# Chunks of 14 columns in place of 28 in the attention passes of a graph layer

### Which function is being tuned?

```python
def _gat_layer(x, src, dst, W, a_src, a_dst, b, n):
    h = x @ W
    al = h @ a_src
    ar = h @ a_dst
    logit = jax.nn.leaky_relu(al[src] + ar[dst], SLOPE)
    alpha = _segment_softmax(logit, dst, n)
    out = jax.ops.segment_sum(alpha[:, None] * h[src], dst, num_segments=n)
    return out + b
...
for _ in range(4):
    x = _gat_layer(x, src, dst, W_std, a_src_std, a_dst_std, b_std, n)
    x = jax.nn.gelu(x, approximate=False)
xcat = jnp.concatenate([in_x, x], axis=1)
return _gat_layer(xcat, src, dst, W_skip, a_src_skip, a_dst_skip, b_skip, n)
```

### Which lines change?

`edges` gets its own `K` and `LOOPS`, which hide the global ones (28 and 14). For kind "gat" a chunk has 14 columns and the loop 28 iterations of two chunks; the other kinds keep 28 and 14. All tiles, transfers and instructions of the pass that are sized by `K` are half as wide and run twice as often. The number of gathers stays the same.

```diff
@@ -582,6 +582,7 @@
     TW = table.shape[1]
     v0 = TW - D if kind != "gat" else 0
     k0 = TW - 2 * D
+    K, LOOPS = (14, 28) if kind == "gat" else (28, 14)
     spread = {"gat": g.d_b1, "dot": g.d_b64, "multi": g.d_b96 if update else g.d_b64}[kind]
     BW = spread.shape[1]
     seed0 = D + 1 if kind == "gat" else 0
```

### What did one profiled run look like?

The page is one execution under the profiler, slowest core; times in us unless marked ns, Lnnn a source line. Parts: engine busy times, 40 slices in busy tenths (PEclk is TensorE's granted clock), DMA queues, the critical chain, the costliest instruction groups (busy, mean ns, idle before and its releaser), DMA issues. The chain is left out here.

```text
span 13901.2 us, 54540 instructions
## 1 busy us (share of the span) xinstructions
PE 1867.7 (13%) x8861; PEld 1671.1 (12%) x8861; DVE 5515.0 (40%) x9285; ACT 2896.3 (21%) x3302; POOL 9369.5 (67%) x8816
## 2 busy tenths in 40 slices
PE   5343210010001000000100010001111321232212
PEld 4343210000000000000000010001101211121111
DVE  5333232222222222222222235443544567747766
ACT  0011011111111111111111122222222334424432
POOL 4888767757775776677577757766665656656654
PEclk7555555555555555555555555555555555555555
DMA  4333322212221221222122223322332333323332
GB/s 154 33 36 36 44 52 49 49 31 51 49 49 32 50 49 42 68 85 85 43 51 49 49 66 109 107 91 88 108 101 79 116 113 124 127 80 117 125 113 73
DMA packets 586156, 1033.51 MB, mean 74 GB/s; under 512 B 313972, under 2 KB 378456, under 8 KB 574840
## 3 DMA queue, kind: packets, MB, share of 16 engines
q0 software_dynamic: 394720, 416.04, 16.4%
q1 hardware_dynamic: 139542, 306.39, 6.4%
q10 hardware_dynamic: 51842, 310.55, 5.6%
HBM read 615.16 MB, written 430.03 MB: 75 GB/s over the span
## 5 line engine op out<-in xcount | busy, mean ns | idle before, releaser
L697 POOL DMA_INDIRECT rows<-d_t,idx x7056 | 7192.3, 1019 | 3082.7 <-issue 2402.1
L873 DVE COPY idx<-src 128x28 int32 x252 | 45.6, 181 | 4842.5 <-DMA rows<-d_t,idx 4750.9
L558 POOL DMA_INDIRECT d_acc<-sums,idx x784 | 1229.8, 1569 | 267.4 <-issue 233.8
L763 ACT COPY state<-values 128x1848 f32<-128x1848 f32 (+1 forms) x252 | 923.1, 3663 | 1603.8 <-issue 954.3
L748 ACT ACTIVATE ps_w<-factors 128x28 f32<-128x28 f32 (+1 forms) x252 | 55.7, 221 | 5041.5 <-issue 4042.6
L956 DVE TENSOR_TENSOR_SCAN values<-ps_keep,values 128x224 f32<-128x224 f32 (+1 forms) x1008 | 1023.5, 1076 | 5.8
L1274 PE MATMUL ps_tails<-ident,tail 128*65 128x128 f32 (+1 forms) x9 | 4.1, 459 | 6836.3 <-DVE wide L1057 6836.3
L940 DVE TENSOR_TENSOR values<-rows,ps_w 128x1792 f32<-128x1792 f32 x252 | 842.9, 3345 | 0.0
L1274 PEld LDWEIGHTS ps_tails<-ident,tail 128*65 128x65 f32 (+1 forms) x9 | 1.5, 167 | 6838.4 <-DVE wide L1057 6838.4
L783 PE MATMUL ps_eT<-ident,e_rows 128*128 128x128 f32 x994 | 283.8, 434 | 3151.0 <-issue 1270.3
L856 DVE TENSOR_TENSOR_SCAN b_f<-ps_same,b_f 128x448 f32<-128x448 f32 (+1 forms) x725 | 623.8, 900 | 57.2 <-issue 28.4
(11 more groups left out here) (273 smaller groups left out, 6299.7 us busy)
## 6 DMA issues: line engine op xcount, KB each, us to landing
d_e<-state ACTq DMA_DIRECT2D x168, 924.0 KB
rows<-d_t,idx POOLq DMA_INDIRECT x7056
d_e<-state ACTq DMA_DIRECT2D x84, 1008.0 KB
b_rows<-d_b SPq DMA_DIRECT2D x60, 1344.0 KB
b_rows<-d_b SPq DMA_DIRECT2D x89, 896.0 KB
e_rows<-d_edge SPq DMA_DIRECT2D x86, 448.0 KB
d_b<-zeros SPq DMA_DIRECT2D x28, 1344.0 KB
d_b<-zeros ACTq DMA_DIRECT2D x1, 25088.0 KB
```

The costliest lines, as they stand in the source:

```text
L558: gp.indirect_dma_start(g.d_acc[r][:, :], offset(idx[:, b, k:k + 1]), sums[:, b, k, :], None, compute_op=ALU.add).then_inc(added[b][r], 16)
L697: gp.indirect_dma_start(rows[:, b, k, :], None, table[:, :], offset(idx[:, b, k:k + 1])).then_inc(s["gathered"][b], 16)
L763: nc.scalar.copy(state[:, b], values[:, b].rearrange("p f k -> p k f")).then_inc(s["states_turned"], 1)
```

### What were the times without the change?

| what | us |
|---|---|
| median of 3 runs | 14034.81 |
| the profiled execution | 13903.16 |
| its span in the profile | 13901.2 |
| GpSimd (POOL) busy | 9369.5 (67%) |
| VectorE (DVE) busy | 5515.0 (40%) |
| ScalarE (ACT) busy | 2896.3 (21%) |
| TensorE (PE) busy | 1867.7 (13%) |
| gathers of all passes (7056, 1019 ns each) | 7192.3 |

### What did the forecast say?

The prediction took GpSimd's chain of gathers to bound the kernel where the change acts. From 14035 us it took 48 us for the pass ends and added 3 us for slow gathers: 13990 us, range 13950 to 14260 us.

### Did it help?

The kernel with chunks of 14 takes 14142.54 us (median of 21 runs, 14034.15 to 14222.17), the kernel before, run beside it, 14022.67 us (13977.26 to 14084.18). The direction of the forecast was wrong.

What follows compares the result with a forecast made beforehand.

Steps and rivals of the forecast that it cites:

- The direction of the forecast: Whole kernel: faster by over 0.2% at 0.53, within 0.2% at 0.12, slower by over 0.2% at 0.35.
- the gathers still run on without waiting: Layer 2 passes, 14 columns: VectorE frees a row buffer in about 4 us, against 17.5 us of gathers in the other.
- The saving at the end of a pass: After a pass's last gather, half-size multiply, scans, copy and store save 9.5 us a pass, some 48 us over five.
- The first term: At the end of a pass, halving the last chunk's multiply, two scans and ScalarE copy saves 5.5 us.
- The slow gathers: From the seventh chunk on, idle and longer gathers make a 28-gather chunk take about 39 us instead of 35.
- The likeliest case: Steady state of a pass: slow gathers follow the columns, so nothing changes; a few microseconds allowed, giving 13990 us.
- the opposite case: Slow gathers come with each chunk: some 22 more a pass at 4 us, about 14425 us; slower by over 0.2%: 0.35.

### Why was the prediction wrong?

**The main cause of the slowdown.** Chunks of 14 double VectorE's steps (register arithmetic, semaphore waits and signals) per gather, and beside GpSimd's stream of gathers those steps stretch from under 0.1 us to 0.70 us or twice that: 342 of 985 in one pass, against 0 of 489 before. VectorE then frees the row buffers late and GpSimd waits 110 us for it in that pass, of which 85 us come back as shorter gathers and shorter gaps. The mean pass took 1101.2 us instead of 1071.5; five times 29.7 us, less 8.7 us saved at each pass's end, is 105 us of the 120 us that the kernel lost. That more steps are enough was shown by adding only them: with chunks of 28 and sixteen tiny awaited VectorE copies more per chunk, about 335 steps a pass were long, GpSimd waited 101 us, passes grew from 1071 to 1089 us, and the kernel took 1.0144 times as long as before (1.0055 to 1.0232). Whether it takes the copies, their signals or the register arithmetic was not separated. Loading the attention column once per pass, storing once per two chunks, and four row buffers in place of two each left the passes of the 14-column kernel at 1089 to 1104 us, and with four buffers another 20 us a pass went between the passes. That the stream of gathers plays its part is supported, not shown. With half of the gathers left out, 46 to 58 steps a pass were long, though VectorE took its steps about twice as fast; but a gather still came every 1.46 us. And the last two passes of the kernel before, of another kind, have 727 and 722 VectorE steps with none long, where a gather comes every 1.63 and 1.65 us.

**The step that failed: "the gathers still run on without waiting".** It set the 4 us in which VectorE frees a buffer against 17.5 us of gathers in the other. The 4 us were right where nothing stretched: in the first chunk the multiply ends 4.1 us after the index copy. But they were taken from VectorE's own durations and assumed that its steps cost nothing. Where steps stretch, the multiply ends up to 16.8 us after the index copy, chunks follow one another up to 25.6 us apart, and GpSimd waits up to 8 us at a time. The prediction put the steps at nothing. The profile's rows before show none of them, and at 28 columns none of VectorE's is long, but the trace before did hold a sign: 54 of SyncE's 113 steps in the second pass took over 0.5 us, up to 2.1 us.

**The saving at the end of a pass: close in sum, partly by luck.** 9.5 us a pass was forecast, 5.5 from halving multiply, scans and copy and about 4 from the store; 8.7 us was measured, 44 us over five passes. The first term was right: from the start of the last multiply to the store's issue 5.3 us were saved. From there to the next stage 7.7 us were saved, but little of it by the store. In the second pass the last packet of the store ended 3.3 us after its issue before and 2.1 us after, while GpSimd's clearing of 41 semaphores, which followed, shrank from 9.1 us to 2.6. With stores of 28 columns kept in a kernel with chunks of 14, the next stage started 7.3 us after the issue. Against these 13.0 us stands that VectorE was behind at the end of a pass: its last multiply started 8.6 us after the last gather on average, not 4.1, which took 4.5 us back.

**The slow gathers: wrong both ways.** The likeliest case left them as they were, the opposite case let them double. They vanished instead, from 181 gathers over 1.0 us in the second pass to none (two at most in the other passes), and 51 us of busy time with them. They did so in these passes of every kernel in which GpSimd paused for VectorE there, the one with added steps and chunks of 28 included, and not with the attention column loaded once and chunks of 28, where it never paused. So they were no cost of a chunk. That they come from how long GpSimd has run without a pause is a reading, not shown: in the last passes of the kernel, of another kind, GpSimd waits for VectorE and has slow gathers as well (154 and 158 in the last two). The measured time lay inside the range of the forecast, but on the side that stood for more slow gathers, which is not what happened.

**Why a gain of 85 us and a loss of 110 us a pass come out so close.** Once a pass is under way a gather costs about 1.40 us in every kernel that starts them all: 1.38 to 1.43 us over the last 616 gathers of a pass. In the second pass, windows over the first 168 gathers and the other 616, the kernel before and then the one after (us, busy time, count; the window after takes in one gather more):

```profile
3104.80:3316.20 211.40, 158.54 (x168) 0.50 0.22 50
3316.20:4176.70 860.50, 632.27 (x616) 0.50 0.21 49
```

```profile
3123.40:3361.10 237.70, 158.61 (x169) 0.50 0.20 44
3361.10:4220.30 859.20, 581.16 (x616) 0.50 0.21 49
```

The last 616 gathers take the same time, 1.40 us each, once as slow gathers and once as 0.94 us gathers with waits. The kernel before gained only at the start: its first 168 gathers ran at 1.26 us, and in the 14-column kernel VectorE stretches from the third chunk on and holds GpSimd to 1.41 us at once. That start is worth 26 us, the whole loss of this pass. What the stretched steps cost in a pass is in the main this head start, not the 110 us of waits. Over all five passes the start lost 21 to 26 us each, and the rest up to 10 us more.

**Left open.** What the engines share that lets one gather through per 1.40 us and stretches steps in units of 0.70 us was not found. It is no backlog of the rows' transfers: the last packet of a gather ended a median of 1.18 us after GpSimd's record of the gather, over the first 168 gathers of the second pass as over the other 616, before the change and after. The effect outlasts the gathers, since GpSimd's own clears were long 20.9 to 27.8 us after the last one. Nor is it the bytes of a row: the pass of the third layer gathers rows of 128 floats in place of 66 and took 1073.7 us for its 784 gathers before the change. The Trainium skill, page "Perfetto Trace Analysis", section "DMA Instruction — HWDGE (DVE, Sync)", says that VectorE and SyncE share the block that writes descriptors for the hardware's own DMA queues. The traces agree in that both of these have long steps and ScalarE has none, but GpSimd's clears were long as well. With SyncE's loads out of the loop of the 14-column kernel 307 to 366 of VectorE's steps a pass were long, as many as with them (290 to 346), so SyncE's use of that block is not the trigger.

### What carries over to other kernels?

Halving a chunk halves the work of a large operation (3.47 to 1.83 us for the multiply) but not the register and semaphore steps around it. Before doing so, count these steps, see whether any engine's are already stretched, and look at the gaps marked "issue" between small operations and at how long signals take to arrive, not only at the busy share. The count alone does not decide: with half of the gathers left out the steps per gather were twice as many as in the slower kernel, and few were long. When a producer's rate stays nearly the same whatever is taken from it (here 1.38 to 1.43 us a gather, with loads, stores or buffers changed), slow instructions and waits may be two forms of one limit; that is how these runs look, though the limit itself was not found.

### What was not expected of the hardware?

- VectorE's register additions and semaphore steps took 0.70 or 1.40 us by the hundred instead of 0.02 to 0.08 us beside a stream of indirect DMAs by GpSimd; within the five passes ScalarE's stayed under 0.07 us in all eight traces.
- GpSimd's clearing of 41 semaphores at the end of a pass took 9.05 to 9.35 us in the kernel before, 2.6 us in the changed one, and 2.7 to 2.9 us with chunks of 28 and more VectorE steps.
- VectorE's signals arrived late: a median of 3.68 us from the end of a multiply to the operation of VectorE itself that waits for it, up to 7.0 us, against 0.32 us.
- With chunks of 28 GpSimd started about 170 gathers at 1.26 us each before it was held to about 1.40 us; VectorE's steps stretched already in the third chunk of 14, after about 42 gathers.
- The same 784 gathers took 1070 to 1072 us with chunks of 28 with or without a transfer by SyncE per chunk, although the slow gathers moved.
